# The closing addition of the unmasked attention, whole or in four column groups

**Profile.** How to read it: one execution, slowest core, us unless ns; L and a number is a source line. 1 busy time by engine, 2 the same in 40 slices (tenths; PEclk the granted TensorE clock), 3 DMA queues, 4 the chain that set the end, 5 groups by cost and what they waited for, 6 DMA issues and landing times.

```text
span 1602.2 us, 32850 instructions
## 1 busy us (share of the span) xinstructions
PE 1361.3 (85%) x13068; PEld 745.7 (47%) x13068; DVE 1332.5 (83%) x1965; ACT 1037.2 (65%) x1884; POOL 428.2 (27%) x495
## 2 busy tenths in 40 slices
PE   3778878879899999898978767879999998999986
PEld 2454535344445453444443333446555555555643
DVE  6988989979879888887798899888788888978743
ACT  3244365465673865765695769886899788989431
POOL 1432141132240422321331240241222313122310
PEclk9697989799999999999999988889999999999988
DMA  6313122200201111002120003011020211101020
GB/s 223 93 54 93 34 68 68 74 15 1 75 15 41 36 41 42 21 22 54 63 89 28 1 1 132 20 41 44 2 71 13 59 39 33 41 5 44 2 81 27
DMA packets 54201, 76.24 MB, mean 48 GB/s; under 512 B 8480, under 2 KB 23840, under 8 KB 53536
## 3 DMA queue, kind: packets, MB, share of 16 engines
q1 hardware_dynamic: 54048, 74.14, 16.2%
HBM read 38.98 MB, written 9.44 MB: 30 GB/s over the span
## 4 chain that ended last, share of the span: by engine, by line
PE 47%; DVE 29%; ACT 10%; issue 7%; POOL 4%; DMA 1%; SPq 1%; ACTq 0%; DVEq 0%; POOLq 0%
PE bank L200 16%; DVE mix_NM L1079 4%; PE bank L1178 4%; PE bank L534 3%; DVE ssm_HS L1537 2%; PE bank L542 2%; PE bank L522 2%; PE bank L992 2%; PE bank L1204 2%; PE bank L557 2%; DVE ffn_m L1133 2%; PE bank L977 2%; POOL attn_P L737 2%; PE bank L495 1%; DVE ffn_Z L1142 1%
## 5 line engine op out<-in xcount | busy, mean ns | idle before, releaser
L1052 ACT ACTIVATE mix_P<-bank 128x512 f32<-128x512 f32 x256 | 142.3, 604 | 50.6 <-PE bank L977 50.2
L1079 DVE TENSOR_REDUCE mix_NM<-bank 128x2 f32<-128x512 f32 x256 | 162.8, 682 | 11.2 <-PE bank L952 10.4
L737 POOL TENSOR_SCALAR_AFFINE_SELECT cross_P<-cross_P 128x256 f32<-128x256 f32 x128 | 90.5, 717 | 272.9 <-ACT cross_P L642 272.4
L1296 POOL TENSOR_TENSOR ffn_room<-ffn_room 128x512 f32<-128x512 f32 x64 | 89.9, 1406 | 263.9 <-ACT ffn_room L1235 167.0
L1537 DVE TENSOR_TENSOR_SCAN ssm_HS<-ssm_DA,ssm_DD 128x1024 f32<-128x1024 f32 x64 | 150.3, 2348 | 10.1 <-ACT ssm_DD L1488 5.5
L737 POOL TENSOR_SCALAR_AFFINE_SELECT attn_P<-attn_P 128x256 f32<-128x256 f32 x128 | 89.6, 713 | 243.7 <-ACT attn_P L642 243.7
L1485 ACT ACTIVATE ssm_DA<-ssm_Z,A_T 128x255 f32<-128x255 f32 x256 | 110.9, 498 | 3.1 <-DVE ssm_HS L1537 2.7
L642 ACT ACTIVATE attn_P<-bank 128x384 f32<-128x384 f32 x128 | 63.8, 498 | 63.1 <-PE bank L523 62.7
L642 ACT ACTIVATE cross_P<-bank 128x384 f32<-128x384 f32 x128 | 62.6, 489 | 50.9 <-PE bank L523 50.5
L1543 DVE TENSOR_TENSOR ssm_HS<-ssm_HS,ssm_CS 128x1024 f32<-128x1024 f32 x64 | 82.0, 1281 | 0.9
L1460 ACT ACTIVATE ssm_Z<-bank 128x512 f32<-128x512 f32 x128 | 72.2, 599 | 13.4 <-PE bank L1374 12.8
(11 more groups left out here) (410 smaller groups left out, 4043.3 us busy)
## 6 DMA issues: line engine op xcount, KB each, us to landing
attn_stack<-attn_P SPq DMA_DIRECT2D x96, 128.0 KB, 2.4
cross_stack<-cross_P SPq DMA_DIRECT2D x96, 128.0 KB, 2.4
ffn_room<-f_gate SPq DMA_DIRECT2D x4, 1024.0 KB, 5.3
XR<-x SPq DMA_DIRECT2D x8, 512.0 KB, 6.8
ffn_room<-f_up SPq DMA_DIRECT2D x4, 1024.0 KB, 5.6
ffn_room<-f_down SPq DMA_DIRECT2D x4, 1024.0 KB, 4.9
x_mid<-XR SPq DMA_DIRECT2D x8, 512.0 KB, 3.0
XR<-x_mid SPq DMA_DIRECT2D x8, 512.0 KB, 3.7
```

Of the source, the lines that this page charges most:

```text
L737: nc.gpsimd.affine_select(out=diagonal, in_=diagonal, compare_op=ALU.is_ge, fill=0.0, base=0, pattern=[[0, 2], [1, P]], channel_multiplier ...
L1052: nc.scalar.activation(self.p[h % 8], bank[b4[h % 2]][:, :], ACT.Exp, scale=HD2 ** -0.5).then_inc(s["p_ready"], 1)
L1079: nc.vector.tensor_reduce(self.nm[:, t, 16 * i + 2 * g:16 * i + 2 * g + 2], bank[b4[u % 3]][:, :].rearrange("p (c k) -> p c k", c=2), AX.X ...
L1296: nc.gpsimd.tensor_tensor(self.inter[q % 2][:, 512 * (g % 2):512 * (g % 2) + 512], self.sg[g % 2], self.up[g % 2], ALU.mult).then_inc(s["i ...
```

**Starting point.**

| | before |
|---|---|
| median of 3 runs | 1605.75 us |
| profiled execution | 1603.94 us, span 1602.2 us |
| granted TensorE clock, mean | 0.939 |
| busy: PE / DVE / ACT / POOL | 85% / 83% / 65% / 27% |
| chain that ended last: PE / DVE / ACT / POOL | 47% / 29% / 10% / 4% |
| the unmasked attention's additions (L1107) | 8 |

**Reference program.**

```python
def _L0_xattn_ref(q, k, v):
    ...
    scores = jnp.einsum('bkgsd,bktd->bkgst', qh, kh) / scale
    weights = jax.nn.softmax(scores, axis=-1)
    out = jnp.einsum('bkgst,bktd->bkgsd', weights, vh)
    return out.transpose(0, 3, 1, 2, 4).reshape(B, S, E)

x = x + _L0_attn_ref(_layernorm(x, axis=-1), ...)
x = x + _L0_xattn_ref(_layernorm(x, axis=-1), ctx_512, ctx_512)
x = x + _L0_ffn_ref(_layernorm(x, axis=-1), ...)
```

**Modification.** The one addition of 128 x 1024 elements becomes four of 128 x 256, each with a turn of its own that waits for the scaling of its group. GpSimd's string gets 24 more letters `f` (the other letters keep their order), the early ones up to 17 turns of other letters ahead of where the whole addition stood. `x_done` counts four to a batch, and two of its three users count with it; `mixing_over`, which stands at `(mix.s["x_done"], B)` with B = 8, is left as it is. The two strings are shown in their first row alone.

```diff
     "pool": (
-        "cafbdddddddddddddddddceddddddddddcddddddddddddddddddceddddddffgddddddeddddddddcdddffhhhehhdhhhdd"
...
+        "cafbdddddddddddddddddceddddddddddcddddddddddddddfddddceddddddffffgddddddefddddddddcdfddfffhhhehh"
...
@@ -1019,7 +1019,7 @@
                 nc.scalar.copy(self.ct.high[:, :], self.cf[:, :]).then_inc(s["cth_ready"], 1)
                 yield
                 if n:
-                    act.wait_ge(s["x_done"], n)
+                    act.wait_ge(s["x_done"], DC * n)
                 self.norm.act_scale(act, self.x(n), n)
                 for t in range(TT):
                     yield
@@ -1102,9 +1102,12 @@
                 if n:
                     pool.wait_ge(s["pv_done"], 2 * DC * n)
                 nc.gpsimd.memset(self.xs[:, :, :, 3 * HD2:4 * HD2], 0.0).then_inc(s["xs_zero"], 1)
-                yield
-                pool.wait_ge(s["o_ready"], DC * (n + 1))
-                nc.gpsimd.tensor_tensor(x[:, :, :], x[:, :, :], self.xn[:, :, :], ALU.add).then_inc(s["x_done"], 1)
+                for c in range(DC):
+                    yield
+                    cols = slice(c * P, (c + 1) * P)
+                    pool.wait_ge(s["o_ready"], DC * n + c + 1)
+                    nc.gpsimd.tensor_tensor(x[:, :, cols], x[:, :, cols], self.xn[:, :, cols], ALU.add
+                                            ).then_inc(s["x_done"], 1)
 
         class Hidden:
 
@@ -1909,7 +1912,7 @@
         units = len(quantised.units)
         items_0, items_a, items_f = len(weights_0.items), len(weights_a.items), len(weights_f.items)
         attended = lambda n: (attn.x_done, TT * (n + 1))
-        mixed = lambda n: (mix.s["x_done"], n + 1)
+        mixed = lambda n: (mix.s["x_done"], DC * (n + 1))
         loaded_middle = lambda n: loaded_row(B + n)
         scanned = lambda n: (ssm.s["x_done"], TT * (n - B + 1))
         crossed = lambda n: (cross.x_done, TT * (B + n + 1))
```

More of the change, by code:

```diff
@@ L86 @@
     "pool": (
-        "cafbdddddddddddddddddceddddddddddcddddddddddddddddddceddddddffgddddddeddddddddcdddffhhhehhdhhhdd"
[L88 to L91, removed]
+        "cafbdddddddddddddddddceddddddddddcddddddddddddddfddddceddddddffffgddddddefddddddddcdfddfffhhhehh"
+        "dhhhddddfgddddddfhdddhhdddfhffhchhhdghhhedhddfddhdddhdfhdddhddddfffcdgechhhhhhfhfhfdffgdddddddhd"
+        "dddddddhhhhhhfehdffffgddddddddddddddddhhhehifhjfjhfhffghhhhhhfhhfhkffghhhjhkhhhhlmnnnnnnnknnnjnn"
+        "nnnnmonnknnnnnnnnnnnnnnmojnnnnnnnnnnnnnnnnjmonnnnnnnnknnnnnnnnjmonnnnnnnknnnnnjnnnnmkonnnnnnnnnn"
+        "nnnnnnmonnnnnnnnknnnnnnnnmonnnnnnnnnnnnnnnno"),
 }
```

**Forecast.** Three chains side by side (two attentions, feed-forward) were taken to bound the kernel, not GpSimd. Two additions, 3.4 us, plus up to 2 us from the product make 5.4 at most; 3.2 kept: 1605.75 - 3.2 = 1602.5 us, range 1597.5 to 1607.

**Outcome.** Run time stayed within half a per cent, down by 0.38%.

The changed kernel took 1603.09 us (median of 20 runs, 1599.25 to 1608.02). The kernel before took 1609.07 us beside it (median of 20 runs, 1603.79 to 1614.69; the 1605.75 us of the table are three of these). The ratio is 0.9962, 95% interval 0.9951 to 0.9973: faster by 0.38%, 6.0 us.

What follows compares the result with a forecast made beforehand.

Steps and rivals of the forecast that it cites:

- A quarter takes about 0.7 us: GpSimd's addition of 256 elements a partition: about 0.7 us, estimated from the slope between two other GpSimd instructions.
- Only the first and sixth batch's additions are on the chain, 1.7 us each: Of eight GpSimd additions, only those at 254.57 and 734.98 us are on the chain that ended last: 3.4 us together.
- the sixth batch's subtraction as ending within 0.1 us of the addition beside it: VectorE's 256-element subtraction at 735.17, taking 2.44 us, was said to end within 0.1 us of GpSimd's addition beside it.
- The last batch's product, 3.25 us instead of 1.23, gives back up to 2 us: Feed-forward's bf16 product at 907.28, on the chain, seems held by the last addition; would give back up to 2 us.
- The limit of 5.4 us: Most the change could gain: 3.4 us from two additions on the chain plus up to 2 us from the last product.
- GpSimd's added work, some 3 us, is absorbed by its idle time: GpSimd, busy 27% of the span, gets some 3 us more work from the quarters, which its idle time absorbs.
- A little over half of the limit is kept: Of at most 5.4 us, 3.2 us is kept, because other chains are close behind and later turns are fixed.
- its rival, at 9.6 us: Early quarters hold back eight masks, products or VectorE operations, 9.6 us lost, ending at 1610 us; slower by over 0.2%: 0.14.

**Why the prediction was right in its time and sign, and where its sum was wrong.**

The prediction was 1602.5 us, 3.2 us less than before, in a range of 1597.5 to 1607; 1603.09 us was measured, 6.0 us less than before in that comparison (ratio 0.9962) and 3.4 us less in a second (0.9977). At equal granted clock the change gives 3.4 to 4.7 us by the comparison that is taken, in a fit of 148 runs with one level for each kernel and group: 4.7 us within one group, 3.4 us within another (there with its second layer's waits restored), 4.3 us across groups. The rest of the 6.0 us goes with the clock or is scatter; the clocks of the first runs of the kernel before were not recorded, so which of the two it is stays open.

**The main cause.** Behind the last scaling of a batch GpSimd now has 0.7 to 0.8 us of addition in place of 2.35 to 2.7 us (1.1 us in the last batch). The time that this gives back is time for which VectorE's own instructions, that have nothing to do with the addition, stood still beside GpSimd's: a subtraction of the sixth batch took 0.81 us instead of 2.44, the last batch's product 1.63 instead of 3.25, a subtraction of the second batch 1.22 instead of 2.83. Measured on VectorE's fixed order from the last scaling to its 24th instruction behind it, the eight batches gained 7.8 us: -0.1, 1.6, 0.9, 0, 0, 0.8, 1.4 and 3.2. In the same stretches VectorE's busy time fell by 7.4 us with the same instructions. In the one batch in which VectorE had waited for the rows themselves, the fifth, the wait of 1.64 us went and nothing was gained.

Two experiments bear on this. With an extra addition kept on GpSimd behind each last quarter, rows just as early, the kernel took 1605.25 us, and at equal clock 2.4 to 3.7 us of the gain went, by the runs that it is set against; by stretches 2.7 us went, all of it in the second, third and seventh batch, where VectorE stood still again. With all four quarters behind the last scaling the kernel took 1610.80 us, 2.1 us more than before at equal clock: the sixth batch's subtraction was as short as with the change, but then the norm waited 1.98 us for the rows. So short pieces are not enough; it takes less work on GpSimd behind the last scaling.

The early quarters cost 3.5 us ahead of the last scaling (3.8 in the other trace of the same kernel). 7.8 - 3.5 = 4.3 us is near the 3.4 to 4.7 us at equal clock, but it is no proof: 1.6 of the 7.8 us are matmuls that ran at the full clock, and the stretch behind the first batch, 0.5 to 1.6 us longer with the change, is not in the sum.

**Point by point.**

- *A quarter takes about 0.7 us.* Right: median 0.734 us, and the stretch from the last scaling's start to the finished rows fell from 2.9 or 3.0 to 1.2 or 1.3 us in seven batches. But beside long VectorE instructions quarters took 1.63 to 2.77 us, which the estimate from undisturbed instructions left out.
- *Only the first and sixth batch's additions are on the chain, 1.7 us each.* This step failed. The chain shows which work ended last, not what comes next once that work is shorter. The first gave nothing: counted from the last scaling the rows came 1.6 us earlier, of which 0.65 us was left at the next batch's subtraction (L1073), and the second of these then ran into the whole addition of the other attention's bias (L731, 2.36 us) and took 2.58 us instead of 1.81. The sixth gave 0.8 us: VectorE was 1.6 us early at the norm, and half was lost in waiting for TensorE's matmuls. The forecast also read the sixth batch's subtraction as ending within 0.1 us of the addition beside it; by its own rows it ends at 737.61 and the addition at 737.33, 0.28 us apart.
- *The last batch's product, 3.25 us instead of 1.23, gives back up to 2 us.* Right: it came down to 1.63 us, 1.6 us. The batch gave another 1.6 us that the forecast had not: from the product's end to the end of the sixteen matmuls of the down projection behind it 4.84 us passed instead of 6.40, at the full clock instead of a clock partly halved, as the windows below show. Whether the change made the clock stay up there is open.
- *The limit of 5.4 us.* Wrong: 7.8 us, or 6.2 without the part that goes with the clock. The chain of the kernel before held a third piece of the same kind, a VectorE subtraction of 2.76 us at 350.07 beside the second batch's addition, which the prediction passed over. It gave 1.6 us. The third and seventh batch gave 0.9 and 1.4 us and showed on the chain by no VectorE or GpSimd piece over 1.4 us, mainly by instructions of 0.18 us that took 0.9 to 1.3 us.
- *GpSimd's added work, some 3 us, is absorbed by its idle time.* Wrong: its busy time grew by 8.9 us (428.2 to 437.1), and 3.5 us of delay ahead of the last scalings came of it. Idle time is not at the place where the quarter stands: in the first batch a quarter stood ahead of the masks on which TensorE waited, and the fourth scaling came 1.7 us later, in the second batch 0.9 us later (0.9 and 2.0 us in the other trace of the same kernel). The prediction named this way to lose as its rival, at 9.6 us; with each quarter waiting for its own scaling but all at the old place these stretches lost 0.6 us in all. That kernel took 1604.61 us, 3.7 us less than before at equal clock and so much like the change, since GpSimd then came late in the third and seventh batch and 0.7 and 1.5 us of what these gain were lost.
- *A little over half of the limit is kept.* No row gave this share. 3.2 us was close to the outcome by luck: two errors, a limit 2.4 us too low and a cost of 3.5 us left out, went against each other.
- *Not in the prediction:* the waits of the second layer, which the change lets go after two batches. Restored, the kernel took 1603.67 us and its trace was that of the change on VectorE within 0.02 us for each stretch behind a fourth scaling; let go alone, 1606.31 us, 0.1 +- 0.8 us from the kernel before at equal clock. No part of the gain from them can be seen.

**What to carry to other kernels.**

Ask of a closing operation on GpSimd what stands still beside it, not only who waits for it: look for short VectorE instructions whose time is several times that of their sisters and whose end falls on the end of a GpSimd instruction. Move work from behind the last producer to ahead of it; cutting it up in its place gained nothing here. Then give each early piece a turn that is not ahead of something on the chain, even if the engine is idle 73% of the time: here the early turns cost most in the first two batches, and late ones lost 0.7 and 1.5 us in the third and seventh; a mixed order, early only where GpSimd came late to the old place, would by these figures keep most of both, an estimate that wasn't tried. And when a counter's step changes, count every wait on it anew: the second layer's waits for all eight batches were left at 8 and let go after two, and putting them right changed nothing in the trace.

**What the runs showed of the hardware.**

**GpSimd and VectorE hold each other up, in both directions.** In the kernel before, a tensor-scalar instruction of 32 columns took 1.31 us beside a GpSimd addition instead of 0.18, while the reduction ahead of it took the same 1.21 us beside that addition as elsewhere. The other way, in the changed kernel:

```profile
337.82 2.47 DVE L805 TENSOR_TENSOR ffn_room<-ffn_room,w_inv 128x2048 f32<-128x2048 f32 x1
338.12 2.77 POOL L1109 TENSOR_TENSOR XR<-XR,mix_XN 128x256 f32<-128x256 f32 x1
340.33 1.64 DVE L808 TENSOR_SCALAR ffn_room<-ffn_room 128x2048 int32<-128x2048 int32 x1
340.84 1.40 POOL L737 TENSOR_SCALAR_AFFINE_SELECT attn_P<-attn_P 128x256 f32<-128x256 f32 x1
```

A quarter of 0.73 us begins 0.3 us after VectorE's 2.47 us instruction and ends 0.6 us after it. The Trainium skill, "SBUF — State Buffer", section "SBUF: two separate sides", states that the two engines share one pair of ports as an "exclusive lock", not a split of the bandwidth: a GpSimd instruction, or a VectorE instruction in a mode that uses two ports or, against a GpSimd instruction that reads SBUF, with two inputs in SBUF, has it for its whole length if it starts first. The trace agrees: the quarter ends behind the end of VectorE's instruction, L1135 in the kernel before ended at 825.91 us, just behind GpSimd's addition at 825.86, and the bf16 product took 3.25, 1.63 or 1.23 us by what GpSimd had beside it.

**A few microseconds at half clock show in the total.** The granted clock of TensorE is either full (2.4 GHz) or half (1.2 GHz) in a stretch, and the mean of a run lay between 0.928 and 0.941; 0.001 of it went with 0.85 us. The windows of the last batch (busy us and instructions of each engine, then the granted clock), kernel before:

```profile
906.60:911.00 4.40, 1.88 (x21) 1.23 (x19) 4.37 (x4) 2.53 (x3) 2.73 (x1) 1.00 0.00 0
911.00:917.00 6.00, 5.93 (x24) 2.71 (x21) 4.10 (x15) 4.58 (x9) 0.89 (x2) 0.72 0.00 0
```

and after:

```profile
907.20:909.90 2.70, 1.51 (x15) 0.89 (x14) 2.67 (x4) 1.24 (x2) 1.10 (x1) 1.00 0.00 0
909.90:914.40 4.50, 4.42 (x28) 2.29 (x27) 4.16 (x15) 4.01 (x7) 0.90 (x2) 1.00 0.00 0
```

The last twelve matmuls of the down projection took 3.78 us at a clock partly halved before, 2.75 us at the full clock after. In both traces with the whole addition the clock fell around these matmuls, and in both TensorE had stood idle for 2.52 us behind the first transposes, waiting for the bf16 product. In the six traces with quarters that pause was 1.19 us, and the clock fell only after the down projection was done, 2.2 us or more behind its end. That fits a shorter pause of TensorE ahead of it, but no run set the pause alone, so the cause isn't shown.
